# An adaLN block on eight cores: the second chunk's row spread moved to GpSimd's queue, and matmuls on zeros at the start

## The diff under test

The store and the load of chunk 1's row leave ScalarE's list and become `spread_second` on GpSimd's queue, ahead of `mod` loads 39 to 42. The four loads of XA for chunk 1 are issued later, in `x_second`: after the row's values are there, the last three of them after the row's store has landed. ScalarE's and VectorE's lists of n = 1 are reordered: `hi(1, 3)`, `lo(1, 3)` and `traw(1, 3)` stand ahead of the row's `apply`. At the start, VectorE clears a quarter of XR and TensorE does 24 matmuls on it, into a bank that is not read; the first `mod` load waits for them.

```diff
+            def x_second():
+                sy.wait_ge(s_lo, 7)
+                sy.wait_ge(s_rs, 2)
+                for i, q in enumerate(APPLY_Q):
+                    if i == 1:
+                        sy.wait_ge(s_e3, 16)
+                    sy.dma_start(out=XA[:, q], in_=x_h[1, q]).then_inc(s_xq[q], 16)
...
+                    if n == 1 and o == 0:
+                        x_second()
-                    if t == 1 and o == 5 and k + 1 < NCH:
+                    if t == 1 and o == 5 and 1 <= k < NCH - 1:
...
+                if u == 0:
+                    gp.wait_ge(s_warm, 1)
...
+            def spread_second():
+                gp.wait_ge(s_rs, 2)
+                gp.dma_start(out=mr_d[1].rearrange("j (p i) -> p j i", i=4),
+                             in_=NT[:]).then_inc(s_e3, 16)
+                gp.wait_ge(s_e3, 16)
+                gp.dma_start(out=mr_of(1), in_=mr_d[1].partition_broadcast(128)
+                             ).then_inc(s_e4, 16)
...
                 if n == 1:
+                    spread_second()
                     for u in range(39, 43):
                         mod_load(u)
...
+            te.wait_ge(s_zero, 1)
+            zero = XR[:, 0].bitcast(BF16)
+            for i in range(24):
+                mm = te.matmul(W[3][:], zero[:, 0:128], zero[:, 0:512], start=True, stop=True)
+            mm.then_inc(s_warm, 1)
             for p in range(2):
                 plain_by_rows(p)
...
             ve.memset(ones[:], 1.0 / D).then_inc(s_ones, 1)
+            ve.memset(XR[:, 0], 0.0).then_inc(s_zero, 1)
             ve.memset(CAR[:], 0.0)
...
+                lo(n, 3)
                 if n == 1:
                     prep_lo(2, 6)
+                traw(n, 3)
+                if n == 1:
                     apply(lp, 0)
                     apply(lp, 1)
-
-                lo(n, 3)
-                traw(n, 3)
...
                     tokens(1, 1, 1, 1)
                     sqrt(1)
-                    spread_store(1)
-                    prep_hi(2, 6)
...
                     md_evict(33)
-                    spread_load(1)
-                    for u in range(34, 37):
+                    hi(n, 3)
+                    md_evict(34)
+                    prep_hi(2, 6)
+                    for u in range(35, 37):
                         md_evict(u)
                     copies(n, CP2, 0, 1)
                     md_evict(37)
                     copies(n, CP2, 1, 2)
                     md_evict(38)
                     copies(n, CP2, 2, 4)
-                    hi(n, 3)
```

More of the change, by code:

```diff
@@ L209, in build_program @@
         s_opl = sem("s_opl")
+        s_zero = sem("s_zero")
+        s_warm = sem("s_warm")
         s_md = sem("s_md")
@@ L254, in build_program @@
         s_c4 = sem("s_c4")
+        s_e3 = sem("s_e3")
+        s_e4 = sem("s_e4")
         s_vr = sem("s_vr")
@@ L941, in apply @@
                     if l < 2:
-                        ve.wait_ge(s_c4, 16 * (l + 1))
+                        ve.wait_ge((s_c4, s_e4)[l], 16)
                     else:
@@ L1336, in tokens @@
                     if K < 3:
-                        sc.wait_ge(s_c3, 16 * K)
+                        sc.wait_ge((s_c3, s_e3)[K - 1], 16)
                     else:
```

## The computation

```python
mod = (silu(c) @ wmod).reshape(16, 6, 1, -1)
sa, ca, ga, sb, cb, gb = (mod[:, i] for i in range(6))
ga, gb = (sign(g) * max(abs(g), 0.25) for g in (ga, gb))
h = layernorm(x) * (1 + ca) + sa                      # x: 16 x 4096 x 1024, f32
y = scan(sigmoid(a) * state + b * (h @ w_in.T + b_in))  # along the 4096 tokens
x = x + ga * (y @ w_out.T + b_out)
h = layernorm(x) * (1 + cb) + sb
x = x + gb * tanh(h @ weight @ aux_weight1 @ aux_weight2 + bias)
```

## Baseline

| what | value |
|---|---|
| time, median of 3 | 1998.64 us |
| the profiled execution: its time, span of its slowest core | 2000.91 us, 1998.6 us |
| spans of the eight cores | 1990.9 to 1998.6 us |
| TensorE busy | 1962.9 us, 98% of the span |
| VectorE, ScalarE, GpSimd busy | 76%, 61%, 5% |
| HBM traffic | 432.00 MB, mean 216 GB/s |
| DMA share, 40 to 150 us; 165 to 268 us | 0.99; 0.93 |
| DMA share, 283 to 318 us, stretch by stretch | 0.94 to 1.02 |
| the four loads of XA for chunk 1: issued at | 269.29 us |
| store of the row, mr_d<-NT: issued at | 296.62 us, from ScalarE's queue |
| load of the row, SQ<-mr_d: issued at | 310.58 us, from ScalarE's queue |
| a block of twelve matmuls at full clock; the one from 333.44 us | 2.59 us; to 337.97 us |
| granted clock 306 to 312 us; 330 to 340 us | 0.56; 0.66 |

### Its profile

The page is one execution under the profiler, slowest core; times in us unless marked ns, Lnnn a source line. Parts: engine busy times, 40 slices in busy tenths (PEclk is TensorE's granted clock), DMA queues, the critical chain, the costliest instruction groups (busy, mean ns, idle before and its releaser), DMA issues.

```text
span 1998.6 us, 27829 instructions; the slowest of 8 cores (1990.9 to 1998.6 us)
## 1 busy us (share of the span) xinstructions
PE 1962.9 (98%) x9952; PEld 904.7 (45%) x9952; DVE 1523.0 (76%) x1139; ACT 1219.2 (61%) x1481; POOL 91.5 (5%) x136
## 2 busy tenths in 40 slices
PE   7999997999999999999999999999999999999998
PEld 3455543444444444444444444444444444444443
DVE  4628896778588976888588958897688958888873
ACT  5645764546865576547755676558755775435484
POOL 0001000000000000000000000000000000000000
PEclk9999998999999999999999999999999999999999
DMA  9999997855697658865786569774886569636577
GB/s 303 335 292 292 278 319 195 263 195 187 168 229 233 217 165 211 247 216 174 184 232 224 196 173 216 225 253 149 199 244 214 198 168 222 209 106 187 195 170 165
DMA packets 65429, 432.00 MB, mean 216 GB/s; under 512 B 8720, under 2 KB 8944, under 8 KB 16400
## 3 DMA queue, kind: packets, MB, share of 16 engines
q1 hardware_dynamic: 46512, 330.47, 51.5%
q0 software_dynamic: 17440, 97.64, 21.5%
q10 hardware_dynamic: 1344, 2.11, 0.4%
HBM read 340.94 MB, written 89.26 MB: 215 GB/s over the span
## 4 chain that ended last, share of the span: by engine, by line
PE 95%; DMA 2%; DVE 1%; ACT 1%; issue 1%; ACTq 0%; DVEq 0%; SPq 0%; POOLq 0%
PE z L607 17%; PE z L609 17%; PE z L612 17%; PE w L607 14%; PE w L609 13%; PE w L612 13%; PE w L629 1%; DMA mr_d<-NT 1%; DMA XR<-wmod 1%; DVE YB L864 0%; PE z L650 0%; PE w L679 0%; PE z L652 0%; PE z L629 0%; PE z L654 0%
## 5 line engine op out<-in xcount | busy, mean ns | idle before, releaser
L607 PE MATMUL z<-OR,WR 128*128 128x512 bf16 x1632 | 619.8, 380 | 6.9 <-ACT SV L1268 5.3
L609 PE MATMUL z<-OR,WR 128*128 128x512 bf16 x1632 | 619.5, 380 | 0.0
L607 PE MATMUL w<-OR,WR 128*128 128x512 bf16 x1280 | 486.4, 380 | 1.1 <-ACT MRW L1222 1.1
L609 PE MATMUL w<-OR,WR 128*128 128x512 bf16 x1280 | 486.1, 380 | 0.0
L612 PE MATMUL z<-OR,WR 128*128 128x512 bf16 x1632 | 419.1, 379 | 0.0
L612 PE MATMUL w<-OR,WR 128*128 128x512 bf16 x1280 | 328.6, 379 | 0.0
L607 PEld LDWEIGHTS z<-OR,WR 128*128 128x128 bf16 x1632 | 159.8, 98 | 203.8 <-issue 15.5
L612 PEld LDWEIGHTS z<-OR,WR 128*128 128x128 bf16 x1632 | 159.8, 98 | 193.1 <-issue 0.8
L609 PEld LDWEIGHTS z<-OR,WR 128*128 128x128 bf16 x1632 | 159.9, 98 | 189.0 <-issue 0.8
L607 PEld LDWEIGHTS w<-OR,WR 128*128 128x128 bf16 x1280 | 125.5, 98 | 154.7 <-issue 7.3
L612 PEld LDWEIGHTS w<-OR,WR 128*128 128x128 bf16 x1280 | 125.4, 98 | 151.4 <-issue 0.8
(11 more groups left out here) (186 smaller groups left out, 2078.5 us busy)
## 6 DMA issues: line engine op xcount, KB each, us to landing
WR<-ws_d SPq DMA_DIRECT2D x168, 1024.0 KB, 7.2
XA<-x SPq DMA_DIRECT2D x32, 1024.0 KB, 14.2
SQ<-xt SPq DMA_DIRECT2D x28, 1024.0 KB, 7.4
out<-XC SPq DMA_DIRECT2D x28, 1024.0 KB, 10.9
out<-XC POOLq DMA_DIRECT2D x28, 1024.0 KB, 13.9
XC<-x POOLq DMA_DIRECT2D x21, 1024.0 KB, 11.5
SS<-mr_d POOLq DMA_DIRECT2D x14, 1024.0 KB, 5.6
XR<-wmod POOLq DMA_DIRECT2D x24, 512.0 KB, 11.4
```

The lines of the kernel that those rows point to most:

```text
L607: te.matmul(ps[:], WR[:, wslot, 0, kk, c], OR[:, oslot, 0, kk, :], start=(first and kk == 0), stop=False, skip_group_check=True)
L609: te.matmul(ps[:], WR[:, wslot, 0, kk, c], OR[:, oslot, 1, kk, :], start=False, stop=False, skip_group_check=True)
```

## A guess before measuring

TensorE, busy for 98% of the span, was taken as the bound, so only its losses could be gained: 1998.6 - 18 (n = 1) - 1.5 (start) = 1979 us, range 1974 to 1987.

## On the chip

Run time went down by 0.57%.

The kernel after takes 1987.58 us, the median of 4 runs (1986.52 to 1989.07), beside 1998.81 us (1998.29 to 2000.18) before: a ratio of 0.9943, 95% interval 0.9926 to 0.9961, about 11 us faster. In some executions, whatever the kernel, the four cores of one die show a lower granted clock and take longer; the times and ratios here leave these out, and where a profiled execution is of that kind, the other four cores are read. The profiled execution took 1989.07 us; its cores span 1979.0 to 1987.2 us, and the slowest is now core 2 (before: core 0).

What follows compares the result with a forecast made beforehand.

Steps and rivals of the forecast that it cites:

- ScalarE's wait: At n = 1, ScalarE stands 11.77 us for the row's store; TensorE's 8.4 us wait for a `mod` result goes.
- The row in time: Row and XA, needed before `lo(1, 4)`, some 25 us after the store's issue, meet less traffic: 17 to 19 us gained.
- The wait of 5.1 us: At n = 1, VectorE stands 17.77 us for the row's load with `lo(1, 3)` behind; TensorE waits 5.12 us.
- The 19 us: Loss at n = 1: waits 8.4 + 1.1 + 5.1, low clock 2.5 + 1.9; 17 to 19 expected back.
- The start: First fourteen matmuls each cost 0.2 us too much, 3 us in all; matmuls on zeros regain 1.5 us.
- The rival named for the other side: Row's store still takes some 14 us, XA's loads and weights 15 us later, about 2001 us; no own chance given.

## Review

### Why the prediction was right in kind and wrong in size

The prediction was 1979 us (1974 to 1987): 18 us from n = 1, the second product of the list, and 1.5 us from the start. The time is 1987.6 us. Faster was right, and so was the place.

The main cause of the 11 us is that ScalarE no longer stands in its list until the row of chunk 1 (the means and inverse deviations, which go to HBM and back to all partitions) has been stored. The program computes `mod` in 48 small steps between its blocks of matmuls. From step 33 to step 38 TensorE needed 25.7 us on average over the cores before and 17.0 us on every core after; from step 33 to step 41, the stretch that holds all that the change moves at n = 1, it needed 95.7 and 84.3 us, and it would need some 79 us without a wait. The kernel after without the matmuls on zeros gains as much (0.9942 of before) as the whole change (0.9943), and with the loads of XA (the second chunk's input) put back at their old place most of it stays (0.9949). No run moves the row to GpSimd's queue without reordering the lists of ScalarE and VectorE, so what each of these two is worth is not shown.

Of the 19.5 us expected, some 8 did not come: 1.5 at the start, about 2 because the sum was that of one core, and about 4 because n = 1 still loses 5.2 us on average, where 1 was left for it.

- **ScalarE's wait: right.** The prediction said that a `mod` result not taken out made TensorE wait 8.4 us, with a low clock after it, and that this would go. It went: the five steps take 8.6 us less on average. Only the small wait of 1.1 us for a later `mod` result, which the sum counted too, is still there on every core.
- **The row in time: the step that failed.** The prediction held that the row and XA, now first needed ahead of `lo(1, 4)` (VectorE's split of the next operand) some 25 us after the row's store is issued, would be there in time, as less traffic meets the row. The store did get faster (5.4 to 8.0 us, from 7.4 to 17.7), though with XA's loads at their old place it took 6.5 to 10.4 us, so lighter traffic from XA is not all of the reason; the rest is open. But the load of the row took 12.3 to 15.5 us where it had taken 6.1 to 12.4: XA's last three loads are released by that same store, and two `mod` loads and the weights are issued right beside it. The wait of TensorE moved from `lo(1, 3)` to `lo(1, 4)`, 0.5 to 5.1 us on seven cores, with matmuls at the slow pace after the longest (0.43 us apart instead of 0.22); between steps 38 and 41 only 2.9 us of 70.1 were gained.
- **What made the row late: traffic, and not XA's alone.** With XA's loads back at their old place the row's load still took 10.8 to 14.7 us. Order alone does not mend it: with `lo(1, 4)` put ahead of the row's `apply` (VectorE's use of it), four cores waited 2.0 to 2.9 us for weights; with the weights ahead as well, the cores waited 3.0 to 6.7 us for evictions behind XA's `apply`, whose tile was late. With three quarters of XA's last three loads left out, the row's load took 8.7 to 10.5 us, and the stretch from step 33 to 41 fell to 80.2 to 81.6 us on the four cores read.
- **The wait of 5.1 us read as `lo(1, 3)`'s.** On core 0 the profile puts it down to an eviction by ScalarE, which ended at 333.14 us; `lo(1, 3)` ran from 330.80 to 333.09 us, behind four steps of `apply`, so the two ended together. On six of the other cores the profile does name the split, for 2.9 to 9.2 us. The reading holds, but the line that the prediction read names ScalarE.
- **The 19 us were one core's.** The prediction summed the waits of core 0, where the stretch loses 19.5 of 98.5 us; over the eight cores the loss is 14.6 to 19.9, on average 16.7 us. The kernel's time is that of whichever core is last, and in the profiled executions that changed from core 0 to core 2. Core 0 itself went from 98.5 to 83.9 us there, 14.6 us less, which is also short of 17 to 19. The same holds for the 3 us of the start: core 0 had fourteen matmuls at the slow pace, the eight cores 6 to 14.
- **The start: 1.5 us were expected, and none shows in the time.** The matmuls did run at the full pace from the first on every core, as the prediction had it. It also named the reason for halving the gain, tiles that come no sooner; that reason takes all of it. On core 2, VectorE split the second pair of rows of the first tile at 15.81 us before and at 16.90 us after, and the second tile at 23.03 and 23.46 us; behind the first tile TensorE now waits 0.5 to 2.9 us per core for such splits, before 0 to 1.8. The Trainium skill (TensorE: Matmul & The Clock Gate, "Wait — 56ns, not 53.3ns?") has 426.7 and 215.7 ns from start to start for 512 columns at the two clocks; the trace agrees with 0.43 and 0.22 us.
- **The rival named for the other side**, 2001 us by a slow store of the row, late weights and a late `lo(1, 4)`: its condition did not come true, as the store took 5.4 to 8.0 us and not some 14. A late `lo(1, 4)` came all the same, by the row's load, but the waits stayed below those that went.

The Trainium skill (DMA: Bandwidth & Descriptors, "Issuing engines are not separate DMA queues") says that transfers issued by ScalarE, SyncE and GpSimd run on the same 16 DMA engines and interleave. The trace agrees for the row's load: on GpSimd's queue it was not faster (12.3 to 15.5 us, from 6.1 to 12.4), and it became faster when SyncE's loads beside it brought less (8.7 to 10.5 us).

### What to carry to other kernels

A DMA issue, with the wait ahead of it, blocks everything behind it in its engine's list: on an engine that others wait for, look for such a wait first, and move it to an engine with nothing to do. Before counting the next wait as gained, add up what has to land in the time that is left, at the bandwidth that the profile shows for that stretch. If the engines are full there, the wait moves from one consumer to the next: here neither another order nor earlier loads ended it, and fewer bytes did. With many cores, sum the loss on all of them, since the slowest core after can be another than before.

### What had not been expected of the hardware

The granted clock in the records reads 1.00 from 10 to 15 us in the kernel before, though eleven matmuls take 4.41 us there: at the program's start the pace of the matmuls shows the clock, and that column does not. A pace that was won can be lost at once: with the matmuls on zeros put alone into the kernel before, five of the eight cores fell back to 0.43 us per matmul, for seven or eight matmuls, at or just behind a wait of 2.11 to 2.44 us for the next rows. In the kernel after, no core fell back at the start, though one waited 2.04 us; in the same kernel with XA's loads at their old place, one core fell back behind a wait of 1.99 us. And the store of one 8 KB row took 4.9 to 17.7 us over the kernels measured.
